# Attention scores as six split products in 48 rows, two heads in the two halves of the array

### What is the reference?

```python
# attention 1: x is (8, 512, 128), 16 heads, hd = 8
q, k, v = (x @ Wq.T) / scale, (x @ Wk.T) / scale, x @ Wv.T      # split into heads
att = softmax(einsum('bthd,bshd->bhts', q, k), axis=-1)
out = einsum('bhts,bshd->bthd', att, v) @ Wu.T + bu
# attention 2: rotary, 16 query heads share 4 key/value heads
scores = einsum("bghsd,bgtd->bghst", Q, K) / sqrt(8)
attn = softmax(scores + causal_mask, axis=-1)
out = einsum("bghst,bgtd->bghsd", attn, V) @ W_o.T
# x = x + layernorm(stage(layernorm(x))) around each; a mixture of experts
# stands between the attentions and a token-shift network behind them
```

### What was edited?

Of the nine products the three smallest are left out: 6 x 8 = 48 rows, with the two rows of the maximum 50. Even heads lie in partitions 0 to 49 and odd heads in 64 to 113, so that the operands of two heads stand in the two halves of TensorE's rows. The order of the parts of a key in the scratch memory is reversed, so that a product's rows are a contiguous part of both. In a unit the two score matmuls of a pair of heads are issued one after the other, then the two exponent matmuls of the pair (the odd head first), then, in the second attention, both mask matmuls. The operand transfers of a group become 12 instead of 8, those of a maximum 4 instead of 2.

```diff
@@ -25,10 +25,12 @@
 HID = 512
 HB = HID // 128
 SPLITS = 3
-TERM_ROWS = SPLITS * SPLITS * HD
-MAX_ROW = 96
+TERMS = [SPLITS - s for s in range(SPLITS)]
+TERM_ROWS = sum(TERMS) * HD
 MAX_PARTS = 2
-ROWS = MAX_ROW + MAX_PARTS
+ROWS = TERM_ROWS + MAX_PARTS
+TILE_ROWS = 64
+PAIRS = NH // 2
 TABLES = 32
 CONSTS = 6
 
@@ -179,8 +181,8 @@
         minus_half = sb("minus_half", [128, 1])
         carry = sb("carry", [128, 2])
         MU = sb("MU", [128, 2])
-        QO = ops[:, 0:2 * NH * T].rearrange("p (c h t) -> p c h t", c=2, h=NH)
-        KO = ops[:, 2 * NH * T:].rearrange("p (c h t) -> p c h t", c=2, h=NH)
+        QO = ops[:, 0:2 * NH * T].rearrange("p (c h t) -> p c h t", c=2, h=NH)[:, :, 0:PAIRS]
+        KO = ops[:, 2 * NH * T:].rearrange("p (c h t) -> p c h t", c=2, h=NH)[:, :, 0:PAIRS]
         P = arena[:, :].rearrange("p (r h t) -> p r h t", r=4, h=HG)
         XN = sb("XN", [128, NT, D])
         XR = sb("XR", [128, NT, D])
@@ -278,14 +280,16 @@
             nc.vector.memset(VO[:, :, :, :, HD:HD + 1], 1.0).then_inc(cleared, 1)
             v.wait_ge(cleared, base + 2)
 
+        def rows_of(r, first, n):
+
+            return slice(r * TILE_ROWS + first, r * TILE_ROWS + first + n)
+
         def fill_operands(sp):
 
-            for k, o in enumerate((QO, KO)):
-                sp.dma_start(o[TERM_ROWS:MAX_ROW].rearrange("p c h t -> p (c h t)").bitcast(F32),
-                             fill[0:MAX_ROW - TERM_ROWS, :]).then_inc(filled, 16)
-            sp.dma_start(KO[MAX_ROW:MAX_ROW + MAX_PARTS].rearrange("p c h t -> p (c h t)").bitcast(F32),
-                         fill[MAX_ROW - TERM_ROWS:, :]).then_inc(filled, 16)
-        FILLED, CLEARED = 48, 2
+            for r in range(2):
+                sp.dma_start(KO[rows_of(r, TERM_ROWS, MAX_PARTS)].rearrange("p c h t -> p c (h t)").bitcast(F32),
+                             fill.rearrange("p (c n) -> p c n", c=2)).then_inc(filled, 16)
+        FILLED, CLEARED = 32, 2
 
         def load_inputs(sp):
             sp.dma_start(X[:, 0:T].rearrange("p (i d) -> p i d", d=D),
@@ -328,7 +332,8 @@
             share = NH // kv_heads
             kg = HG // share
             KROWS = kv_heads * HD
-            QK_DMAS = 8
+            QK_DMAS, M_DMAS = 4 * SPLITS, 2 * MAX_PARTS
+            keys_at = (lambda h: h // share) if share > 1 else (lambda h: h // 2)
 
             def keys(i):
                 return (i + 1) * 128 if causal else T
@@ -411,25 +416,26 @@
                                       P[:, u % 4, j, q0(t):T], start=(t == 0), stop=(t == NT - 1))
                     m.then_inc(S["pv_done"], 1)
 
-                def score_t(b, bi, u, half):
+                def score_t(b, bi, u, half, j):
 
                     g, t = divmod(u, NT)
                     n = b * UNITS * 2 + u * 2 + half
-                    if half == 0 and t == 0:
-                        pe.wait_ge(m_loaded[g], (b + 1) * 16 * MAX_PARTS)
-                    if not (isinstance(b, int) and b == 0 and u == 0):
+                    h = g * HG + half * 2 + j
+                    if half == 0 and j == 1 and t == 0:
+                        pe.wait_ge(m_loaded[g], (b + 1) * 16 * M_DMAS)
+                    if j == 1 and not (isinstance(b, int) and b == 0 and u == 0):
                         pe.wait_ge(S["p_ready"], n - 1)
-                    for j in range(2):
-                        h = g * HG + half * 2 + j
-                        kv = h // share
-                        m = pe.matmul(PB[half][:, j * 512 + q0(t):j * 512 + T],
-                                      KO[0:ROWS, bi % 2, kv, t * 128:(t + 1) * 128], QO[0:ROWS, bi % 2, h, q0(t):T],
-                                      start=True, stop=not causal)
-                        if causal:
-                            at = j * 512 + q0(t)
+                    r = rows_of(h % 2, 0, ROWS)
+                    m = pe.matmul(PB[half][:, j * 512 + q0(t):j * 512 + T],
+                                  KO[r, bi % 2, keys_at(h), t * 128:(t + 1) * 128], QO[r, bi % 2, h // 2, q0(t):T],
+                                  start=True, stop=not causal)
+                    if causal and j == 0:
+                        for k in range(2):
+                            at = k * 512 + q0(t)
                             m = pe.matmul(PB[half][:, at:at + 128], mask_b[:, :], ident_b[:, :],
                                           start=False, stop=True)
-                    m.then_inc(S["b_full"], 1)
+                    if j == 0:
+                        m.then_inc(S["b_full"], 1)
 
                 def score(b, bi, u, j):
 
@@ -443,30 +449,26 @@
                         pe.wait_ge(qk_loaded[g], (b + 1) * 16 * QK_DMAS)
                     if not (isinstance(b, int) and b == 0 and u == 0 and j < 2):
                         pe.wait_ge(S["a_free"], n - 1)
-                    m = pe.matmul(PA[j % 2][:, 0:keys(i)], QO[0:MAX_ROW, bi % 2, h, i * 128:(i + 1) * 128],
-                                  KO[0:MAX_ROW, bi % 2, h // share, 0:keys(i)], start=True, stop=True)
+                    r = rows_of(h % 2, 0, TERM_ROWS)
+                    m = pe.matmul(PA[j % 2][:, 0:keys(i)], QO[r, bi % 2, h // 2, i * 128:(i + 1) * 128],
+                                  KO[r, bi % 2, keys_at(h), 0:keys(i)], start=True, stop=True)
                     m.then_inc(S["a_full"], 1)
 
                 def unit(b, bi, u):
                     st = stages(bi)
                     ahead = score_unit(b, bi, u)
 
-                    if ahead:
-                        score(*ahead, 0)
-                    if "attend" in st:
-                        score_t(b, bi, u, 0)
-                    if ahead:
-                        score(*ahead, 1)
-                    if "attend" in st and u > 0:
-                        values(b, bi, u - 1)
-                    if "finish" in st and u == 0:
-                        values(b - 1, bi - 1, UNITS - 1)
-                    if ahead:
-                        score(*ahead, 2)
-                    if "attend" in st:
-                        score_t(b, bi, u, 1)
-                    if ahead:
-                        score(*ahead, 3)
+                    for half in range(2):
+                        if ahead:
+                            score(*ahead, 2 * half)
+                            score(*ahead, 2 * half + 1)
+                        if "attend" in st:
+                            score_t(b, bi, u, half, 1)
+                            score_t(b, bi, u, half, 0)
+                        if half == 0 and "attend" in st and u > 0:
+                            values(b, bi, u - 1)
+                        if half == 0 and "finish" in st and u == 0:
+                            values(b - 1, bi - 1, UNITS - 1)
                     if u in MISC and MISC[u][1] in st:
                         misc(b, bi, u)
                 return unit
@@ -591,7 +593,8 @@
                     g, t = divmod(u, NT)
                     i = NT - 1 - t
                     v.wait_ge(S["a_full"], b * UNITS * NT + u * NT + j + 1)
-                    mx = MX[:, bi % 2, g, i, j:j + 1]
+                    at = j % 2 * 2 + j // 2
+                    mx = MX[:, bi % 2, g, i, at:at + 1]
                     if causal:
                         nc.vector.memset(carry[:, j % 2:j % 2 + 1], 0.0)
                         ins = nc.vector.tensor_tensor_reduce(
@@ -647,7 +650,7 @@
                         mb = b + 1 if item == "m0" else b
                         if not (isinstance(mb, int) and mb == 0 and g < 2):
 
-                            v.wait_ge(m_loaded[(g + 2) % NG], (mb + 1 if g >= 2 else mb) * 16 * MAX_PARTS)
+                            v.wait_ge(m_loaded[(g + 2) % NG], (mb + 1 if g >= 2 else mb) * 16 * M_DMAS)
                         nc.vector.tensor_copy(MT[:, g % 2, :], PMb[0:MAX_PARTS * HG, 0:T]).then_inc(S["misc_free"], 1)
                     elif item == "out" and part == 0:
                         v.wait_ge(S["misc_full"], misc_count(b, bi, u))
@@ -701,7 +704,8 @@
                     sp.wait_ge(S["split"], (b + 2) * 8 + 4 * (k + 1))
                     heads = kv_heads if k else NH
                     for s in range(SPLITS):
-                        dst = scratch["k" if k else "q"][bi % 2, s * HD:(s + 1) * HD, 0:heads * T]
+                        at = SPLITS - 1 - s if k else s
+                        dst = scratch["k" if k else "q"][bi % 2, at * HD:(at + 1) * HD, 0:heads * T]
                         sp.dma_start(dst.rearrange("d (h t) -> h d t", h=heads),
                                      SPL[0:heads * HD, k, s, :]).then_inc(S["k_scratch" if k else "q_scratch"], 16)
 
@@ -716,23 +720,30 @@
                         sp.wait_ge(S["b_full"], (b * UNITS + (g + 1) * NT) * 2)
                     sk, sq = scratch["k"][bi % 2], scratch["q"][bi % 2]
                     n = SPLITS * HD
-                    kc = slice(g * kg * T, (g + 1) * kg * T)
-                    qc = slice(g * HG * T, (g + 1) * HG * T)
```

(34 more changed lines are left out.)

### What did one profiled run look like?

How to read it: one execution, slowest core, us unless ns; L and a number is a source line. 1 busy time by engine, 2 the same in 40 slices (tenths; PEclk the granted TensorE clock), 3 DMA queues, 4 the chain that set the end, 5 groups by cost and what they waited for, 6 DMA issues and landing times. The chain is left out here.

```text
span 1458.0 us, 26355 instructions
## 1 busy us (share of the span) xinstructions
PE 1281.5 (88%) x7410; PEld 693.9 (48%) x7410; DVE 1213.2 (83%) x3765; ACT 879.8 (60%) x1244; POOL 530.1 (36%) x658
## 2 busy tenths in 40 slices
PE   2989999999999867899999999829999999999965
PEld 0223333333333245677877777513544444545453
DVE  4768997889888888799999999947888678778767
ACT  1256665666666774688888887603655445555642
POOL 0321321313300565355655556623434134230135
PEclk9999999999999987999999999957999789889977
DMA  7633222133130001011111111141111101110001
GB/s 190 152 92 78 50 51 61 39 65 71 40 67 1 2 1 38 31 50 44 49 45 43 50 44 44 43 86 56 47 33 47 42 25 50 46 35 23 2 15 43
DMA packets 44150, 72.47 MB, mean 50 GB/s; under 512 B 9252, under 2 KB 27556, under 8 KB 43684
## 3 DMA queue, kind: packets, MB, share of 16 engines
q1 hardware_dynamic: 44040, 71.15, 18.7%
HBM read 58.14 MB, written 12.45 MB: 48 GB/s over the span
## 5 line engine op out<-in xcount | busy, mean ns | idle before, releaser
L514 ACT ACTIVATE arena<-PB 128x1024 f32<-128x1024 f32 (+3 forms) x512 | 441.4, 864 | 324.5 <-PE PB L430 172.9
L446 PE MATMUL PA<-ops 96*128 96x512 bf16 (+3 forms) x1024 | 374.0, 369 | 62.6 <-DMA ops<-scratch_q 24.3
L602 DVE TENSOR_REDUCE MX<-PA 128x1 f32<-128x512 f32 x512 | 337.9, 682 | 76.1 <-PE PA L446 70.0
L597 DVE CUSTOM_DVE_ANT_0 W<-PA,W 128x256 f32<-128x256 f32 (+3 forms) x512 | 244.0, 484 | 85.4 <-issue 78.6
L425 PE MATMUL PB<-ops 98*128 98x512 bf16 (+3 forms) x1024 | 294.0, 354 | 6.1 <-DMA ops<-MT 4.4
L446 PEld LDWEIGHTS PA<-ops 96*128 96x128 bf16 x1024 | 102.1, 100 | 370.0 <-DVE MX L602 176.3
L410 PE MATMUL PV<-arena,VO 128*32 128x512 f32 (+3 forms) x2048 | 240.7, 543 | 5.5 <-ACT arena L514 5.5
L1057 DVE TENSOR_TENSOR HL<-arena,HH 128x512 fp32r<-128x512 f32 x256 | 231.5, 936 | 1.2 <-ACT HH L1261 1.2
L1257 ACT ACTIVATE arena<-PB,W 128x512 f32<-128x512 f32 x256 | 177.2, 692 | 74.7 <-DVE HL L1057 47.1
L1261 ACT ACTIVATE HH<-PB,W 128x512 fp32r<-128x512 f32 x256 | 177.1, 692 | 0.0
L540 POOL TENSOR_TENSOR MS<-zero,MX 128x16 bf16<-128x16 f32 x64 | 13.7, 215 | 425.1 <-DVE MX L602 260.8
(11 more groups left out here) (161 smaller groups left out, 1788.3 us busy)
## 6 DMA issues: line engine op xcount, KB each, us to landing
G<-gates SPq DMA_DIRECT2D x64, 256.0 KB, 3.2
ops<-scratch_k SPq DMA_DIRECT2D x96, 96.0 KB
ops<-scratch_q SPq DMA_DIRECT2D x128, 64.0 KB
scratch_q<-SPL SPq DMA_DIRECT2D x48, 128.0 KB, 2.3
ops<-scratch_q SPq DMA_DIRECT2D x64, 96.0 KB
ops<-scratch_q SPq DMA_DIRECT2D x128, 32.0 KB
W<-w_dram SPq DMA_DIRECT2D x2, 2048.0 KB, 12.9
ops<-fill_dram SPq DMA_DIRECT2D x4, 768.0 KB
```

The lines of the kernel that those rows point to most:

```text
L446: m = pe.matmul(PA[j % 2][:, 0:keys(i)], QO[0:MAX_ROW, bi % 2, h, i * 128:(i + 1) * 128], KO[0:MAX_ROW, bi % 2, h // share, 0:keys(i)], st ...
L514: nc.scalar.activation(P[:, u % 4, 2 * half:2 * half + 2, q0(t):T], PB[half][:, :].rearrange("p (j s) -> p j s", j=2)[:, :, q0(t):T], ACT. ...
L597: ins = nc.vector.tensor_tensor_reduce(out=MASKED[:, j % 2, 0:keys(i)], in0=PA[j % 2][:, 0:keys(i)], in1=mask_w[:, T - keys(i):T], scale=1 ...
L602: ins = nc.vector.tensor_reduce(mx, PA[j % 2][:, 0:keys(i)], AX.X, ALU.max)
```

### How long did it take before?

| | |
|---|---|
| time, median of 3 | 1453.64 us (1448.17 to 1456.77) |
| span of the profiled execution | 1458.0 us |
| PE (TensorE) busy | 1281.5 us, 88% |
| PE weight loads | 693.9 us, 48% |
| DVE (VectorE) busy | 1213.2 us, 83% |
| ACT (ScalarE) busy | 879.8 us, 60% |
| POOL (GpSimd) busy | 530.1 us, 36% |

### What happened to the run time?

The edit cost 0.80% of the run time.

The changed kernel takes 1465.12 us (median of 11 runs, 1457.73 to 1473.36), the kernel before 1454.01 us (11 runs, 1444.67 to 1462.41). The ratio is 1.0080, 95% interval 1.0051 to 1.0108: slower by 0.8%, about 11 us, where 25 us less were forecast. The time lies in the stated range of 1392 to 1468 us, but on the wrong side of the kernel before.

What follows compares the result with a forecast made beforehand. With TensorE relieved, VectorE's 3.0 us a unit was to bound the first attention, plus a 0.4 us stall. Gains of 23 + 5 - 3 = 25 us gave 1429 us, range 1392 to 1468.

Steps and rivals of the forecast that it cites:

- 3 us forecast: Start of both attention phases: maxima and operands go in more, smaller transfers, costing perhaps 3 us.
- the phase starts: Starts of the two attention phases, where the more numerous, smaller transfers were to cost perhaps 3 us together.
- 23 us forecast: First attention: 0.18 us won in each of 128 units as the period falls to 3.4 us, 23 us.
- a period of 3.58 us a unit: First attention before the change: 346 score matmuls in 310 us, four to a unit, taken as 3.58 us a unit.
- a stall of VectorE of 0.4 us: First attention, each unit: both scores go out together and the second pair waits behind the values; VectorE stalls 0.4 us.
- the 0.6 us a unit: First attention: difference between the 3.58 us period and VectorE's 3.0 us of work, not all of it expected back.
- 0.85 us a unit: First attention: eight matmuls a unit become four pairs running at once, so TensorE sheds about 0.85 us a unit.
- 5 us forecast: Second attention: pairing sheds 0.5 us a unit, less changes of array form; net 0.04 us a unit, 5 us.
- strongest way to slower: Idler TensorE granted 1.2 GHz more often: 0.25 us more a unit, about 1485 us; slower overall given 0.21.

### Why was the prediction wrong?

**The main cause: two costs, each larger than the net loss of 11 us.** The maxima arrive late, 13.5 us, and the new order of the matmuls holds the first attention up, about 18 us. With both taken out again the kernel takes 1427.4 us, about what was forecast.

- The negative maxima of a group went in two transfers and go in four. With them merged back into two transfers and all else as changed, the kernel took 1447.1 us instead of 1465.1 us, 0.9987 of the kernel before (0.9955 to 1.0019). By the ratios that is 13.5 us.
- In a unit both scores of a pair now stand ahead of the exponent matmuls. With merged maxima and, in the first attention alone, the old order (score, both exponent matmuls, score), the kernel took 1427.4 us, 0.9808 of the kernel before (0.9738 to 0.9877), and the first attention fell from 455.8 to 438.1 us. The new order put alone on the kernel before, with its whole-array matmuls, cost 16 us (ratio 1.0132, 1.0061 to 1.0204).

**The maxima: 3 us forecast, 13.5 us measured, and in another place.** The prediction gave all the smaller transfers 3 us, at the starts of the two phases, and overlooked that TensorE may have to wait for the maxima at any group. In the second attention it stood idle for them for 12.0 us, at seven of 32 groups, and not at all before; with merged maxima for 2.1 us. Two things meet there. The queue takes 10.1 us on average to issue the 24 operand transfers of two groups, where 16 took 6.5, and maxima that become ready meanwhile stand behind them, up to 3.5 us. Then four transfers take 2.4 us to issue, for 1.2 us. Either alone is cheap: the kernel before with the maxima in four transfers took 0.35% more, within its uncertainty of none, and with merged maxima behind the same 24 transfers the loss is gone.

**At the phase starts the sign was wrong.** The prediction expected to lose there. The waits of the score matmuls for query operands fell from 24.3 to 11.0 us in total, and the stretch between the attentions was 7 us shorter in the changed kernel, 13 us with merged maxima. That fits the bytes read, 58.1 to 46.3 MB, in spite of more transfers; it was not tried by itself.

**The first attention: 23 us forecast, 5 us lost.** The prediction took a period of 3.58 us a unit before, 3.0 us of work for VectorE, and a stall of VectorE of 0.4 us from the new order: 3.4 us after. It was right that VectorE's work makes up most of the new period, and right in the size of the stall, which no row of its own had given. The step that failed is the period before, and with it the 0.6 us a unit that seemed free to win.

- 346 score matmuls in 310 us give 3.58 us, and that average is true: the trace has all 1024 of them. But it mixes full steps of 55.1 us, 3.44 us a unit, with the first and the fourth step, 62.2 and 61.1 us, which stayed long after the change (63.2 and 60.2 us). VectorE worked for 3.09 us of the 3.44, so it was idle for only 0.35 us a unit, not 0.6.
- The new order leaves it idle for 0.40 us a unit, and 3.09 and 0.40 make the 3.49 us measured (55.9 us a step). The stall took everything that there was to win, and a little more. The last step, at a granted clock of 0.88 for 0.97, lost 3.0 of the 5.3 us.

TensorE was to shed 0.85 us a unit, 13.6 us a step; its busy time fell by 4.2. Pairs of matmuls do run at once, two in 0.39 us, but between 130 and 230 us only 33 of 114 pairs started within 0.05 us of each other. A second score often had to wait for VectorE to free its bank, 49.1 us in total for 13.1 before. That such a wait also holds back the exponent matmuls behind it is the likeliest reason for the price of the order. With the old order a score is issued beside an exponent matmul of the other half of the array; 67 such pairs started together in the same stretch, VectorE was idle for 4.3 us a step, and the step took 53.2 us.

**The second attention: 5 us forecast, 18 us lost.** In the profiled executions 16 of these are gone with merged maxima (411 to 395 us), 10 of them idle time for the maxima; since that execution of the changed kernel was its slowest, the 16 may be some us too many. What is left is that the halves gained nothing there: 395 us at a granted clock of 0.91 against 393 us at 0.92. The prediction's strongest way to slower was this clock, for an idler TensorE. It was right to name it: with the new order the whole-array kernel was granted 0.98 and took 380 us, and the halves 0.91. But the idle share is no guide to it. The halves with the old order left TensorE busy for 571 of 581 us and were granted 0.55, and 48 rows without halves kept it busy for 727 of 731 us at 0.51.

**What the parts make together.** The kernel with merged maxima and the old order in the first attention lies within 2 us of the time forecast for the change, 1429 us. That is luck in the sum, for the parts differ. In the profiled executions it gains 14 us in the first attention (forecast 23), loses 2 in the second (forecast 5 gained), and gains 9 between them and 3 at the ends (forecast 3 lost).

Open is why the old order with halves loses the clock in the second attention and not in the first, and why 48 rows of the whole array lose it in both.

### What carries over to other kernels?

Splitting operands over the halves of the array multiplies the small transfers. If TensorE waits for one of them at every group, count how many transfers stand ahead of it in the same queue, and merge it first. Two matmuls that may run at once need not be of the same kind: if the second of two scores must wait for a bank, pair each score with a matmul that doesn't, and keep independent work ahead of the waiting one, not behind. Take the period of a loop from one full step, and look at every step by itself: an average over steps with different limits promised 0.6 us a unit to win where there was 0.35.

### What did the runs show of the hardware?

- Two bf16 matmuls of 48 or 50 rows in the two halves of the rows take 0.39 us together for 512 columns, as one does alone, if both can start. They need not be of one kind: a score and an exponent matmul, into different banks, started 0.01 us apart.
- A matmul of 48 rows took as long as one of 96 (0.39 and 0.38 us for 512 columns). The kernel that used 48 rows of the whole array ran at the 1.2 GHz level: 2135.0 us for 1453.5 us. With the two halves in use the full steps of the first attention were granted 1.00, with matmuls of 0.39 us.
- The granted clock of the second attention ranged over 0.98, 0.94, 0.92, 0.91, 0.88, 0.55 and 0.51 in kernels that do nearly the same work there, with the same number of matmuls, and its length over 380 to 731 us. The order of a few matmuls (0.88 to 0.55) and the rows in use (0.92 to 0.51) moved it most.
- A row can show a granted clock of 1.00 where the matmuls last as long as at a recorded 0.50 (0.60 us for a score, 0.38 us at full clock); the durations are the surer sign.
- Four transfers of 2 KB take 2.4 us to issue, two of 4 KB 1.2 to 1.3 us: the count matters, not the size.
